# Experts' tokens turned one expert ahead, first product in halves of 977 columns, alternate semaphore banks for the stages

## The diff under test

In the experts stage `xT` gets two buffers. The tokens of expert e + 1 are turned during the second product of expert e, one tile after each tile of the product. The first product runs half by half (all 8 blocks of F for tokens 0 to 511, then for tokens 512 to 976), and the second product's first four tiles wait for the first half alone. The first expert's tokens are loaded in 8 pieces. The weights of experts 0 and 1 are loaded by ScalarE's queue at the start of routing. The loops over experts are unrolled.

Between stages, the semaphores of a stage are cleared in ranges of consecutive numbers, without a barrier behind, and are given back one stage later; GpSimd's DMA semaphores alternate between two banks; blocks end without GpSimd's drain. The clearing inside the gather is left out where it runs once, as is that of the recurrent layer's first sweep, and the barrier behind a choice of variants. In the second layer the projection of a tile moves one and two slots later, by halves. The last store is cut into partitions 0 to 111 and 112 to 124.

```diff
     def end_stage(self):
-        clear(self, self.stage_sems + self.pool_dma_sems)
-        for sem in self.stage_sems:
+        self.nc.gpsimd.dma_reset()
+        nums = sorted(sem.num for sem in self.stage_sems + self.pool_banks[self.stage % 2][0:self.pool_dma_used])
+        first = 0
+        for i in range(1, len(nums) + 1):
+            if i == len(nums) or nums[i] != nums[i - 1] + 1:
+                self.nc.gpsimd.sem_clear(range(nums[first], nums[i - 1] + 1))
+                first = i
+        for sem in self.ended_sems:
             self.nc.release_semaphore(sem)
-        self.stage_sems = []
+        self.ended_sems, self.stage_sems = self.stage_sems, []
         self.pool_dma_used = 0
+        self.stage += 1
...
-    with nc.Block() as block:
+    with nc.Block(no_gpsimd_drain=True) as block:
...
             fixed()
-    nc.all_engine_barrier()
...
-            clear(k, sems)
+            if fixed is not None:
+                clear(k, sems)
...
# routing, ScalarE, ahead of its loop
+                for u in range(2):
+                    act.dma_start(k.w1s[:, u], w1[u].rearrange("(k p) f -> p k f", p=P)).then_inc(S["wl"], 16)
+                    act.dma_start(k.w2s[:, u], w2[u].rearrange("(f p) d -> p f d", p=P)).then_inc(S["wl"], 16)
+                    act.dma_start(k.b2s[:, u], b2[u:u + 1].rearrange("o d -> (o d)").partition_broadcast(P)).then_inc(S["wl"], 16)
...
# experts, SyncE
+                for n in range(TB):
+                    sp.dma_start(xr[:, 0, n:n + 1], rows(0)[:, n:n + 1]).then_inc(s_first[n], 16)
...
# experts, TensorE
+                for n in range(TB):
+                    turn(0, n)
...
+                for e in range(EX):
...
+                    for i in range(FB * HB):
+                        h, f = i // FB, i % FB
+                        a, z = halves[h]
+                        if f == 0:
+                            pe.wait_ge(S["tc"], TB * e + (h + 1) * TB // HB)
...
+                        for kk in range(2):
+                            mm = pe.matmul(psh[:, i % 4, 0:z - a], w1s[:, u, kk, f * P:(f + 1) * P], xT[:, u, kk, a:z],
+                                           start=(kk == 0), stop=(kk == 1))
+                        mm.then_inc(S["h"], 1)
...
+                    for n in range(TB):
+                        h = n * HB // TB
+                        if n * HB % TB == 0:
+                            pe.wait_ge(S["hc"], FB * HB * e + FB * (h + 1))
...
                         for f in range(FB):
...
+                        mm.then_inc(S["y"], 1)
+                        if e + 1 < EX:
+                            turn(e + 1, n)
...
# second layer, TensorE
+                        for t in begun(g - 4):
+                            project(t, 1)
+                        for t in begun(g - 3):
+                            project(t, 0)
                         for t in begun(g - 2):
-                            project(t)
-                        for t in begun(g - 1):
                             turn(t)
...
# recurrent layer, the last store
-                    sp.dma_start(out3[:, a:b], k.x3s[0:CU, a:b]).then_inc(S["st"], 16)
-                sp.wait_ge(S["st"], 16 * len(chunks))
+                    for lo, hi in ((0, CU // 16 * 16), (CU // 16 * 16, CU)):
+                        sp.dma_start(out3[lo:hi, a:b], k.x3s[lo:hi, a:b]).then_inc(S["st"], 16)
+                sp.wait_ge(S["st"], 16 * 2 * len(chunks))
...
-            clear(k, sems)
+            if not opening:
+                clear(k, sems)
```

More of the change, by code:

```diff
@@ L33, in pool_dma_sem @@
     def pool_dma_sem(self, name):
-        if self.pool_dma_used == len(self.pool_dma_sems):
-            self.pool_dma_sems.append(self.nc.alloc_semaphore(name=f"pool_dma{self.pool_dma_used}"))
+        bank = self.pool_banks[self.stage % 2]
+        if self.pool_dma_used == len(bank):
+            bank.append(self.nc.alloc_semaphore(name=f"pool_dma{self.stage % 2}_{self.pool_dma_used}"))
         self.pool_dma_used += 1
-        return self.pool_dma_sems[self.pool_dma_used - 1]
+        return bank[self.pool_dma_used - 1]
     def end_stage(self):
-        clear(self, self.stage_sems + self.pool_dma_sems)
-        for sem in self.stage_sems:
+        self.nc.gpsimd.dma_reset()
[6 more added lines that the diff above has]
+        for sem in self.ended_sems:
             self.nc.release_semaphore(sem)
-        self.stage_sems = []
+        self.ended_sems, self.stage_sems = self.stage_sems, []
         self.pool_dma_used = 0
+        self.stage += 1
 def rest(k, eng, sem, value):
@@ L848, with stage_route @@
 ROUTE = 27 + 2 * STEPS
[L851 removed]
+def stage_route(k, x, gate_w, gate_b, w1, w2, b2):
     nc, D, NT, EX = k.nc, k.D, k.NT, k.EX
@@ L972, in _ @@
                         powers(ends[m])
+                act.wait_ge(S["wl"], 16 * 6)
             @block.vector
@@ L1091, in stage_experts @@
     s_w, s_v, s_x, s_c = ((S[a + "0"], S[a + "1"]) for a in ("w", "v", "x", "c"))
+    s_first = [k.sem(f"x_f{n}") for n in range(CS // P)]
+    halves = [(a, min(a + 512, k.CAP)) for a in range(0, k.CAP, 512)]
+    HB = len(halves)
+    assert HB * 512 == CS and TB % HB == 0
     with ExitStack() as st:
@@ L1103, in stage_experts @@
         pst, psh, psy = ps_("pst", [P, 2, 512]), ps_("psh", [P, 4, 512]), ps_("psy", [P, 2, 512])
-        HB = CS // 512
-        with nc.Block() as block:
+        rows = lambda e: k.buf[e * CS:(e + 1) * CS].rearrange("(a p) d -> p a d", p=P)
+        with nc.Block(no_gpsimd_drain=True) as block:
             @block.sync
             def _(sp):
+                for n in range(TB):
+                    sp.dma_start(xr[:, 0, n:n + 1], rows(0)[:, n:n + 1]).then_inc(s_first[n], 16)
                 sp.dma_start(b1r[:], b1.rearrange("e (f p) -> (e f) p", p=P)).then_inc(S["b"], 16)
[L1109 to L1118, removed]
@@ new lines, in _ @@
+                for e in range(1, EX):
+                    u = e % 2
+                    if e >= 2:
+                        sp.wait_ge(S["tp"], TB * (e - 1))
+                    sp.dma_start(xr[:, u], rows(e)).then_inc(s_x[u], 16)
+                    if e >= 2:
+                        sp.wait_ge(S["yc"], TB * (e - 1))
+                        sp.dma_start(w1s[:, u], w1[e].rearrange("(k p) f -> p k f", p=P)).then_inc(s_w[u], 16)
+                        sp.dma_start(w2s[:, u], w2[e].rearrange("(f p) d -> p f d", p=P)).then_inc(s_v[u], 16)
+                        sp.dma_start(b2s[:, u], b2[e:e + 1].rearrange("o d -> (o d)").partition_broadcast(P)).then_inc(s_c[u], 16)
@@ L1120, in _, with turn @@
             @block.tensor
             def _(pe):
+                def turn(e, n):
+                    u = e % 2
+                    if e == 0:
+                        pe.wait_ge(s_first[n], 16)
+                    elif n == 0:
+                        pe.wait_ge(s_x[u], 16 * ((e + 1) // 2))
+                    t = TB * e + n
+                    if t >= 2:
+                        pe.wait_ge(S["tc"], t - 1)
+                    for kk in range(2):
+                        mm = pe.transpose(pst[:, n % 2, kk * P:(kk + 1) * P], xr[:, u, n, kk * P:(kk + 1) * P], k.ident[:])
+                    mm.then_inc(S["tp"], 1)
@@ L1122, in _ @@
+                for n in range(TB):
+                    turn(0, n)
                 pe.wait_ge(S["b"], 16)
-                pe.transpose(pst[:, 0, 0:EX * FB], b1r[:], k.ident[0:EX * FB, 0:EX * FB]).then_inc(S["bt"], 1)
+                pe.transpose(psy[:, 0, 0:EX * FB], b1r[:], k.ident[0:EX * FB, 0:EX * FB]).then_inc(S["bt"], 1)
                 pe.wait_ge(S["bc"], 1)
[L1125 to L1139, removed]
-                        for f in range(FB):
[L1141 to L1155, removed]
@@ new lines, in _ @@
+                for e in range(EX):
+                    u = e % 2
+                    if e >= 2:
+                        pe.wait_ge(s_w[u], 16 * (e // 2))
+                    for i in range(FB * HB):
[3 more added lines that the diff above has]
+                            pe.wait_ge(S["tc"], TB * e + (h + 1) * TB // HB)
+                        n = FB * HB * e + i
+                        if n >= 4:
+                            pe.wait_ge(S["hc"], n - 3)
+                        for kk in range(2):
+                            mm = pe.matmul(psh[:, i % 4, 0:z - a], w1s[:, u, kk, f * P:(f + 1) * P], xT[:, u, kk, a:z],
+                                           start=(kk == 0), stop=(kk == 1))
+                        mm.then_inc(S["h"], 1)
+                    if e >= 2:
+                        pe.wait_ge(s_v[u], 16 * (e // 2))
+                    for n in range(TB):
+                        h = n * HB // TB
+                        if n * HB % TB == 0:
+                            pe.wait_ge(S["hc"], FB * HB * e + FB * (h + 1))
+                        t = TB * e + n
+                        if t >= 2:
+                            pe.wait_ge(S["yc"], t - 1)
+                        for f in range(FB):
```

(105 more changed lines are left out.)

10 lines of the change are left out of this document (5 added, 5 removed).

## What the kernel has to compute

```python
logits = x @ gate_w + gate_b
probs = softmax(logits)
idx, prb = argmax(probs), max(probs)
pos = cumsum(one_hot)[idx] - 1
kept = pos < C                                   # C = ceil(1.25 * 6250 / 8) = 977
buf = zeros((E, C, D)).at[idx, pos].set(x, mode='drop')
hmid = relu(einsum('ecd,edf->ecf', buf, w1) + b1[:, None, :])
ybuf = einsum('ecf,efd->ecd', hmid, w2) + b2[:, None, :]
y = nan_to_num(ybuf[idx, min(pos, C - 1)] * (prb * kept)[:, None])
```

## Where the time went without the edit

| what | value |
|---|---|
| median of 3 runs | 4646.22 us (4645.78 to 4651.95) |
| profiled execution: its own time, its span | 4647.93 us, 4646.2 us |
| busy PE / DVE / ACT / POOL | 81% / 40% / 19% / 35% |
| mean granted TensorE clock | 0.865 |
| gather, 784 indirect loads: GpSimd busy | 753.2 us, 961 ns each |
| second layer, 784 indirect loads: GpSimd busy; idle that PE ended | 770.4 us, 983 ns each; 8.8 us |
| first product of the experts, PE busy | 231.0 us |
| second product of the experts, PE busy | 223.2 us |

### Profiler output for the unedited kernel

How to read it: one execution, slowest core, us unless ns; L and a number is a source line. 1 busy time by engine, 2 the same in 40 slices (tenths; PEclk the granted TensorE clock), 3 DMA queues, 4 the chain that set the end, 5 groups by cost and what they waited for, 6 DMA issues and landing times. The chain is left out here.

```text
span 4646.2 us, 64849 instructions
## 1 busy us (share of the span) xinstructions
PE 3767.1 (81%) x19849; PEld 2867.8 (62%) x19850; DVE 1840.3 (40%) x5512; ACT 889.8 (19%) x2492; POOL 1642.8 (35%) x1753
## 2 busy tenths in 40 slices
PE   3999999977788878776999765666777777999993
PEld 1444454467777777654656545555555557999993
DVE  3444410033434343362112373233444543444684
ACT  0333333300000000041111170000000002444452
POOL 1000000067777777521000137777777750000000
PEclk9999999978877787757999886688888898999996
DMA  4323333333334333322222144344455544433331
GB/s 151 125 116 126 119 128 145 148 108 109 109 111 110 111 110 111 93 77 85 71 75 75 40 148 135 111 127 134 148 155 166 173 143 138 149 113 115 105 110 74
DMA packets 213029, 545.40 MB, mean 117 GB/s; under 512 B 42697, under 2 KB 111158, under 8 KB 197919
## 3 DMA queue, kind: packets, MB, share of 16 engines
q1 hardware_dynamic: 124496, 302.44, 19.3%
q0 software_dynamic: 83376, 235.38, 17.4%
q10 hardware_dynamic: 4896, 4.46, 0.3%
HBM read 363.19 MB, written 178.51 MB: 117 GB/s over the span
## 5 line engine op out<-in xcount | busy, mean ns | idle before, releaser
L724 POOL DMA_INDIRECT a_msg<-scratch_hrel,k_rel_row x784 | 753.2, 961 | 1080.6 <-issue 1075.1
L1488 POOL DMA_INDIRECT b_msg<-scratch_gtab,k_src_row x784 | 770.4, 983 | 271.1 <-issue 262.0
L658 PE MATMUL r_psm<-k_w,r_xnT 128*128 128x512 f32 x1568 | 741.4, 609 | 0.9 <-ACT r_xnT L601 0.9
L827 PE MATMUL a_ps<-a_hit,a_msg 128*128 128x128 f32 x3136 | 566.3, 355 | 182.9 <-DMA a_msg<-scratch_hrel,k_rel_row 179.2
L1537 PE MATMUL b_ps<-b_hit,b_msg 128*128 128x128 f32 x3136 | 511.7, 332 | 206.2 <-DMA b_msg<-scratch_gtab,k_src_row 199.6
L827 PEld LDWEIGHTS a_ps<-a_hit,a_msg 128*128 128x128 f32 x3136 | 525.5, 262 | 217.0 <-DVE a_hit L766 139.4
L1537 PEld LDWEIGHTS b_ps<-b_hit,b_msg 128*128 128x128 f32 x3136 | 479.6, 241 | 250.4 <-issue 166.7
L1912 PE MATMUL l_psg<-k_hall,k_whhT 128*128 128x128 f32 x4672 | 565.9, 279 | 5.7 <-DVE k_hall L2029 5.4
L1912 PEld LDWEIGHTS l_psg<-k_hall,k_whhT 128*128 128x128 f32 x4672 | 543.2, 193 | 13.3 <-DVE k_hall L2029 5.9
L658 PEld LDWEIGHTS r_psm<-k_w,r_xnT 128*128 128x128 f32 x1568 | 278.1, 191 | 273.7 <-issue 251.9
L610 ACT COPY r_hst<-r_psm 128x512 f32<-128x512 f32 x392 | 229.5, 586 | 518.2 <-PE r_psm L658 518.1
(11 more groups left out here) (255 smaller groups left out, 3845.6 us busy)
## 6 DMA issues: line engine op xcount, KB each, us to landing
scratch_hrel<-r_hst SPq DMA_DIRECT2D x98, 1024.0 KB
l_xr<-scratch_xrow SPq DMA_DIRECT2D x146, 512.0 KB, 3.6
scratch_xrow<-n_xs SPq DMA_DIRECT2D x50, 512.0 KB, 3.3
a_msg<-scratch_hrel,k_rel_row POOLq DMA_INDIRECT x784, 2.8
b_msg<-scratch_gtab,k_src_row POOLq DMA_INDIRECT x784, 2.8
scratch_buf<-k_zpad POOLq DMA_DIRECT2D x8, 1024.0 KB, 6.5
x_xr<-scratch_buf SPq DMA_DIRECT2D x8, 1024.0 KB, 6.5
x_w1s<-in_L_ffn_w_dram SPq DMA_DIRECT2D x8, 1024.0 KB, 10.7
```

The source lines that it names most:

```text
L658: mm = pe.matmul(psm[:, c % 4], xnT[:, u, kk], k.w[:, kk, c * 512:(c + 1) * 512], start=(kk == 0), stop=(kk == 1))
L724: pool.indirect_dma_start(msg[:, q, j], None, table, bass.IndirectOffsetOnAxis(ap=rows[:, g, j:j + 1].bitcast(U32), axis=0)).then_inc(s_m[ ...
L827: mm = pe.matmul(ps[:, u, kk, 0:WIN], msg[:, q % SL, j, kk * P:(kk + 1) * P], hit[:, u, j], start=(j == 0), stop=(j == PER - 1))
L1488: pool.indirect_dma_start(msg[:, q, j], None, k.gtab, bass.IndirectOffsetOnAxis(ap=k.src_row[:, g, j:j + 1].bitcast(U32), axis=0)).then_in ...
```

## Forecast, written ahead of the run

The prediction took TensorE to bound the experts, engine waits the seams, and five of 16 DMA engines the last store; 4646 - 46 - 35 - 38 + 9 = 4536 us, stated as 4535 us, between 4495 and 4575 us.

## Timing with the edit

Faster: a run takes 3.3% less time than it did.

The changed kernel takes 4494.81 us (median of 4 runs, 4490.91 to 4496.25) against 4646.0 us for the kernel before on the same chip: a ratio of 0.9674, 95% interval 0.9657 to 0.969, or 151 us less. The time lies 0.2 us under the stated range and 40 us under the stated time; the direction was right, the gain was 111 us in the forecast and 151 us on the chip. The profiled execution took 4494.84 us, its span is 4493.1 us.

A forecast was written before the change was run, and what follows sets the result against it.

The forecast's parts named there:

- The second layer: Second layer: paced by GpSimd's issues, with 8.8 us of idle time ended by TensorE; nothing from the later projection.
- The experts: Experts stage, bound by TensorE: narrower columns, fewer waits, unbroken turning and an earlier start, together about -46 us.
- Narrower columns: Experts, second half of the first product: 465 columns instead of 512, 10.6 us less.
- Waits and turning: Experts: waits before three groups mostly go, 20 us; turning stays on TensorE without its broken pipeline, 10 us less.
- The earlier start: Experts: first product begins some 5 us sooner, since the first tokens come in pieces.
- The seams: Between stages: range clears without a barrier save about 5 us at each of seven seams, -35 us.
- The store: Last store: spread over 16 engines instead of five, -30 us, and -8 us for the clearing that follows.
- The cost in routing: Before routing: ScalarE issues six loads, broadcast ones holding its queue, less what the first tile's load hides: +9 us.
- The strongest way to a slower kernel: 56 interleaved turns each break TensorE's pipeline 1.3 us, seams and store bring nothing, routing starts late: 4667 us; slower 0.02.

## Looking back

### Why the direction was right and the gain too small

The forecast was 4535 us, 111 us less, as a sum of four terms and one cost; the chip gave 151 us less, and 153 us between the two spans. The largest part of the gain is the experts stage, 56.3 us, which the forecast had in kind. What made the gain too small in the forecast is above all the second layer, 34.5 us, which it had put at nothing.

- **The second layer: 0 us forecast, 34.5 us measured. This is the step that failed.** It said that the layer is paced by GpSimd's issues of indirect loads, with only 8.8 us of idle time ended by TensorE, so that later projections would bring nothing. The idle time of the pacing engine was the wrong thing to read. GpSimd may run seven groups of loads ahead of TensorE, and TensorE used up most of that lead: it stood still for 102.2 us for the tile that VectorE was just normalising, fell behind, and its last sum began 29.5 us after the last load was issued. GpSimd hardly noticed; the bill came at the end. By the traces the tile was late because VectorE stood in its turn for TensorE: 291.4 us for the projection of the tile before, which both engines had in the same slot (one pass of their loops), ahead of the normalisation in VectorE's stream. The change moves more than the projection: VectorE adds the bias to a projection a slot behind it, and the normalisation and its turning come one slot later; no run moved one of these steps alone. With that the two waits are 60.9 and 4.0 us, and the last sum begins 7.6 us after the last load. The 34.5 us are 21.9 us of that lag, 7.2 us of the load loop and 5.4 us of the last projections. The cause is shown both ways: the new order alone, in the kernel before, took 4609.79 us against 4657.2 us (ratio 0.9906, interval 0.9885 to 0.9927), and the old order put back into the changed kernel took 4543.97 us, where, on the same chip, the changed kernel with late but uncut projections took 4498.18 us. The waits went with it: 4.1 us in the one, 98.4 against 10.7 us in the others. The delay does it; the cut into halves adds nothing measurable.

- **The experts: 46 us forecast, 56 us measured; the main cause of the whole gain.** No part of the change brought more (56.3 of 153 us between the spans). Narrower columns were put at 10.6 us; with 512 columns again the stage took 9.2 us longer. Waits and turning were put at 30 us: the interleaved turning is worth 19.7 us, shown by a run (with all turning behind the second product the stage from the first product on took 465.1 us instead of 445.4 us), and the waits before the two products, 4.1 + 6.9 us before, are 0.3 us: 30.4 us. The waits before the products, which the order by halves should end, are read from the traces; no run put the old order of the halves back. The earlier start was put at 5 us and is 5.2 us (13.0 to 7.8 us from the first load's issue to the first product). Not in the forecast was the clock: with the second half at 512 columns again the first product takes 222.7 us in the changed stage against 231.0 us before, 8 us less for the same work. The granted clock had fallen at the starts of four of the eight first products (29.22, 29.86, 30.32 and 30.66 us, against 27.73 us for each of the others: 9.1 us) and falls at one in the changed kernel, the first (0.69; 28.89 us against 26.38 us). These terms make 53 us; some 3 us are not assigned. That the change keeps the clock up is not shown: no run found what makes it fall, so these 8 us may be chance.

- **The seams: 35 us forecast, 29 us measured.** The forecast had seven of them at 5 us; six became shorter by 2.2 to 8.5 us each, 4.8 us in the mean, and the seventh, behind the constants, brought next to nothing (the last product of the relations starts 0.5 us earlier). The longest gains are behind the gather, whose own clearing went (14.8 to 8.4 us up to the first turned tile; 11.3 to 1.5 us up to routing's first load), and behind routing (39.6 to 31.1 us from the last turned tile to the experts' first load, with routing's last scatters between). This was read from the two traces; no run changed the clearing alone, so ranges, barriers and drains are not told apart.

- **The store: 38 us forecast, 34 us measured.** From its issue to the end of the span it took 63.1 us, now 29.0 us. About 27 us of that are the transfer (put at 30 us) and about 7 us what follows it (put at 8 us): the DMA engines fell idle some 49 us after the first issue, now some 21 us after it. Before, a DMA share of 0.32, about 5 of 16 engines, moved 134 GB/s; cut into 112 and 13 partitions it ran at a share of 0.94 and 310 GB/s. The Trainium skill's page "DMA: Bandwidth & Descriptors", section "Why a DMA increments its semaphore by 16 and not by 1", says how many engines a copy gets: the largest number up to 16 that divides the slowest dimension of both sides. For 125 partitions that is 5 and for 112 it is 16, and the trace agrees on both sides. This too is read from the traces; the store was not run alone.

- **The cost in routing: 9 us forecast, 4 us measured from its first turned tile on, 7.5 us from its first load on, and by another way than thought.** The forecast had ScalarE held up by issuing the weights' loads; the broadcast ones did hold its queue for 1.90 and 5.73 us, the last until 1955.7 us, but ScalarE's first work waited on for VectorE until 1957.8 us. What came late were routing's own loads, which went beside the weights' at a DMA share of 0.75 to 1.09 (1948 to 1958 us). The first turned tile waited for the gate's bias and began 6.9 us after the first load's issue instead of 3.4 us. The first sum then waited for the tokens: VectorE's row there reads as follows after (timeline; before, the same instruction waited for TensorE alone, 3.56 us). No run took the early loads out, so this is read from the traces.

```profile
1949.95 5.73 ACTq L975 DMA_DIRECT2D k_b2s<-in_L_ffn_b_dram  x1
...
1956.68 0.42 DVE L995 TENSOR_TENSOR k_accT<-g_psa,g_xb 128x256 f32<-128x256 f32 x1 [9.52 <-DMA g_xb<-in_x_dram]
```

- **The strongest way to a slower kernel did not come about.** It had each interleaved turning of a tile break TensorE's stream for 1.3 us, 73 us in all; its sum also takes off 17 us of gains without saying which. On the timeline the second product goes on 0.22 us after a turn begins, and the waits ahead of its group sum to 0.0 us:

```profile
2176.35 0.38 PE L1150 MATMUL x_pst<-k_ident,x_xr 128*128 128x128 f32 x2
...
2176.57 3.62 PE L1184 MATMUL x_psy<-k_w2s,x_hT 128*128 128x256 f32 x16
```

### What to carry to other kernels

Where a fast feeder runs ahead of a consumer through several buffers, the feeder's idle time does not say whether the consumer keeps up: compare the last start of both, and count the waits of the consumer. A step that needs another engine's answer from the same slot should be put one slot later, in an in-order stream above all; here that alone was worth 34 to 54 us of 4657 us. Work that stands between two long products, such as turning the next tokens, is cheaper here as single tiles inside the product before (0.22 us a tile, against 5.1 us for eight in one piece between two products of the kernel before).

### What the runs showed of the hardware that was not expected

The granted TensorE clock fell inside the experts stage of the kernel before, at the starts of the first products of experts one, three, four and five and not of the other four, with TensorE busy. Windows of 7 us near the starts of the first five experts' first products; columns: window, us, PE, PEld, DVE, ACT, POOL, clock, DMA share, GB/s.

```profile
2144.00:2151.00 7.00, 6.92 (x13) 3.21 (x14) 0.03 (x1) 1.38 (x2) 0.00 (x0) 0.78 1.06 368
2207.00:2214.00 7.00, 6.98 (x17) 3.15 (x18) 0.00 (x0) 2.06 (x3) 0.00 (x0) 1.00 1.03 379
2270.00:2277.00 7.00, 7.00 (x14) 2.97 (x13) 0.00 (x0) 1.62 (x3) 0.00 (x0) 0.76 1.03 392
2333.00:2340.00 7.00, 6.99 (x11) 2.93 (x12) 0.00 (x0) 1.27 (x2) 0.00 (x0) 0.62 1.00 375
2396.00:2403.00 7.00, 6.48 (x11) 2.72 (x10) 0.89 (x3) 0.69 (x1) 0.00 (x0) 0.52 0.98 358
```

At 0.52 nearly the whole window ran at the lower of the two levels, 1.2 instead of 2.4 GHz. At 0.62 TensorE passed 11 instructions in 7 us, at 1.00 17. Ahead of each of these windows TensorE had turned tokens with waits between (about 5 us of it). After the change the start of the first expert's first product, and the same stretch of the second, third and fourth expert, read:

```profile
2122.00:2130.00 8.00, 7.87 (x13) 3.52 (x14) 0.00 (x0) 1.46 (x4) 0.00 (x0) 0.69 0.62 210
2180.00:2187.00 7.00, 7.00 (x19) 3.26 (x18) 1.61 (x4) 2.06 (x3) 0.96 (x1) 1.00 0.60 167
2236.00:2243.00 7.00, 7.00 (x18) 3.09 (x17) 1.45 (x4) 2.14 (x4) 0.92 (x1) 1.00 0.60 169
2291.00:2298.00 7.00, 7.00 (x20) 3.31 (x20) 1.61 (x4) 2.06 (x3) 0.89 (x1) 1.00 0.56 156
```

Two things stood beside the fall: the broken turning ahead, and the DMA load (a share of 1.0 before, 0.6 after). Neither is enough by itself, nor are both together. With the turning put back behind the second product, experts two to seven had both again: eight tiles turned with waits between, and then a DMA share of 0.93 to 0.97 in the first 7 us of the first product. The clock stayed at 1.00 in five of these six windows and fell, to 0.77, in the seventh expert's alone. Over 20 us around two of these starts that run reads:

```profile
2180.00:2200.00 20.00, 19.62 (x53) 9.12 (x54) 2.27 (x6) 6.79 (x10) 0.73 (x1) 1.00 0.67 216
2240.00:2260.00 20.00, 20.00 (x52) 9.27 (x51) 0.78 (x3) 7.44 (x11) 0.00 (x0) 1.00 0.59 204
```

In the kernel before, experts two, six and seven had both as well (shares of 1.03, 1.00 and 1.00) and kept 1.00. What makes the clock fall at one start and not at the next is open.

The old order of the second layer cost 34.5 us between the traces of before and after and 45.8 us among the later runs, on another chip. In its late part the granted clock was 0.91 (3693 to 3793 us of the kernel before) and 0.82 (3611 to 3711 us with the old order put back). A lower clock would make an order that TensorE paces dearer, but that was not tried by itself.
